# Gelu's half of the MLP product apart, table loads ahead of the waits, smaller local weights, the root on GpSimd, PSUM operands, and a new order of the queues

### What does this kernel compute?

```python
h = _layernorm(x, axis=-1) * (1 + ca) + sa
x = x + ga * _L0_attn_ref(h, ...)          # long + same-segment attention, fused
h = _layernorm(x, axis=-1) * (1 + cb) + sb
x = x + gb * _L0_ffn_ref(h, ...)           # two times _layer:

def _layer(x, wqkv, qs, ksc, wo, lg, lb, w1, b1, w2, b2):
    q, k, v = jnp.split(shift_token(x) @ wqkv, 3, axis=-1)       # 8 heads of 64
    q, k = rotary_xpos(l2norm(q) * qs, l2norm(k) * ksc)
    x = x + local_attention(q, k, v) @ wo                        # key in [query-64, query]
    h = shift_token(x)
    h = (h - mu) / jnp.sqrt(var + 1e-05) * lg + lb
    a, g = jnp.split(h @ w1 + b1, 2, axis=-1)                    # 341 hidden each
    return x + (a * jax.nn.gelu(g, approximate=False)) @ w2 + b2
```

### What does the change do?

The hidden product is split in two steps: "gg" makes Gelu's half in banks of its own, "ga" the other half; Gelu waits for "gg" alone and frees its banks when it ends. A table load is put in ScalarE's queue ahead of the first step that needs the other table, in front of its waits. The transposed local weights are packed in 320 columns (the third transpose overwrites the 64 zero columns), and the first product reads 192 columns for 256. GpSimd makes the first norm's root by a power of -0.5, without the Newton step; the sign and factor that this step left are taken out of the modulation. The later norms write the intermediate back in PSUM, so that the last step's second inputs lie there. The choice of the segment fuses a compare and a multiply. The cost model has new durations, charges TensorE 0.094 us for a change of tile shape and ScalarE 1.283 us for a table load, and WHEN and the period are other numbers, so every queue has another order.

```diff
-PERIOD_US = 115.2741
+PERIOD_US = 87.2397
...
-        op("ga", *v, on="pe", us=2.76, lag=0.2, after=[("f_h", b, 1 + l)],
-           opens=[("bank", "GA", *v, t) for t in range(HCH)] + [("gat", "GAT", *v), ("gel", "GELS", *v)], closes=[("HF", b, 1 + l)])
-        op("ga_gelu", *v, on="act", us=3.7, after=[("ga", *v)])
+        op("gg", *v, on="pe", us=1.38, lag=0.2, after=[("f_h", b, 1 + l)], opens=[("bank", "GG", *v, i) for i in range(2)],
+           closes=[("HF", b, 1 + l)])
+        op("ga", *v, on="pe", us=1.38, lag=0.2, after=[("f_h", b, 1 + l)], opens=[("bank", "GA", *v, i) for i in range(2)],
+           closes=[("HF", b, 1 + l)])
+        op("ga_gelu", *v, on="act", us=1.12, after=[("gg", *v)], opens=[("gel", "GELS", *v)], closes=[("GG", *v, i) for i in range(2)])
...
+            if on == "pe" and TILES.get(n[0]) != tile:
+                start = max(start, free[on] + DRAIN_US)
+            if on == "act" and TABLES.get(n[0], tables) != tables:
+                start = max(start, free[on] + TABLE_US)
...
+            def xrstd(b):
+                settle("xrstd", b)
+                pool.wait_ge(*done("stats", b))
+                if b >= 1:
+                    pool.wait_ge(*done("norm", b - 1))
+                pool.tensor_scalar(xve[:], xmv[:, :, 1], LN_EPS, None, ALU.add).then_inc(pow_step, 1)
+                pool.wait_ge(pow_step, POWS[("xrstd", b)])
+                pool.tensor_tensor(xrs[:], xve[:], minus_half[:, :].broadcast_to([P, NT]), ALU.pow).then_inc(end("xrstd", b), 1)
...
-                act.activation(PTs[:, slot("PTS", b, l, h)], bank("LT", b, l, h)[:, 0:3 * P], ACT.Copy).then_inc(end("lt_copy", b, l, h), 1)
+                act.activation(PTs[:, slot("PTS", b, l, h)], bank("LT", b, l, h)[:, 0:2 * P + WIN], ACT.Copy).then_inc(end("lt_copy", b, l, h), 1)
...
-                act.wait_ge(*done("ga", b, l))
...
+                act.wait_ge(*done("gg", b, l))
...
-                act.preload_act_table_set(EXP_TABLES)
...
+            loaded = EXP_TABLES
+            for _, n in PLAN:
+                if n[0] in steps:
+                    if table(n[0]) not in (None, loaded):
+                        loaded = table(n[0])
+                        act.preload_act_table_set(loaded)
+                    steps[n[0]](*n[1:])
...
-                dve.tensor_tensor(leq[:], lg, lmax[:].unsqueeze(2).broadcast_to([P, NT, NSEG]), ALU.is_ge).then_inc(hot_step, 1)
-                dve.wait_ge(hot_step, 4 * b + 2)
-                dve.tensor_tensor(lwt[:], leq[:], rev, ALU.mult).then_inc(hot_step, 1)
+                for t in range(NT):
+                    dve.scalar_tensor_tensor(out=lwt[:, t, :], in0=lg[:, t, :], scalar=lmax[:, t:t + 1], in1=rev[:, t, :],
+                                             op0=ALU.is_ge, op1=ALU.mult).then_inc(hot_step, 1)
...
-                    dve.scalar_tensor_tensor(out=hF[:, slot("HF", b, n)], in0=ln, scalar=-3.0, in1=xc, op0=ALU.add, op1=ALU.mult)\
+                    dve.scalar_tensor_tensor(out=hF[:, slot("HF", b, n)], in0=var, scalar=-3.0, in1=xc, op0=ALU.add, op1=ALU.mult)\
...
-                for k in range(3):
-                    ins = pe.transpose(bank("LT", b, l, h)[:, P * k:P * k + P], Pr[:, slot("PR", b, l, h), P * k:P * k + P], ident)
+                to, pr = bank("LT", b, l, h), Pr[:, slot("PR", b, l, h)]
+                for k, at in enumerate((0, P, P + WIN)):
+                    ins = pe.transpose(to[:, at:at + P], pr[:, P * k:P * k + P], ident)
...
-                            ins = pe.matmul(o, vv[:, 0, :], pp[:, 0:S], start=True, stop=False)
+                            ins = pe.matmul(o[:, 0:P + WIN], vv[:, 0, :], pp[:, 0:P + WIN], start=True, stop=True)
```

More of the change, by code:

```diff
@@ L170, in ops @@
         for k in range(2):
-            op("mparts", b, k, on="dve", us=0.75, after=[("s_max", b, p) for p in range(PAIRS // 2 * k, PAIRS // 2 * k + PAIRS // 2)]
+            op("mparts", b, k, on="dve", us=0.79, after=[("s_max", b, p) for p in range(PAIRS // 2 * k, PAIRS // 2 * k + PAIRS // 2)]
                + [("mturn", b - 1, k)])
@@ L231, in plan @@
     order = []
+    tile, tables = None, "exp"
     def place(kind, skip=()):
@@ L268, in plan @@
         on, us, lag, _, opens, closes = todo[n]
+        if on == "pe":
+            us, first_us = PRODUCT_US[n[0]]
+            us = CLOCK * (us + (first_us if TILES.get(n[0]) != tile or start > free[on] + 0.03 else 0))
+            tile = TILES.get(n[0])
+        elif on == "act":
+            tables = TABLES.get(n[0], tables)
         at[on] += 1
@@ new lines @@
+    "stats": {(): 117.829},
+    "xrstd": {(): 122.446},
+    "norm": {(): 136.618},
+    "xnt": {(): 138.861},
+    "h": {(): 141.244},
+    "xb": {(): 144.917},
+    "logit": {(): 171.32},
+    "hot": {(): 175.37},
+    "oht": {(): 179.131},
+    "oht_copy": {(): 180.923},
+    "oht_rows": {(): 184.138},
+    "qk": {(0,): 167.532, (1,): 162.077},
+    "qk_copy": {(0,): 170.133, (1,): 162.29},
+    "qk_split": {(0,): 181.235, (1,): 180.993},
+    "scatter": {(0,): 185.984, (1,): 182.035},
+    "sing": {(): 229.619},
@@ new lines @@
+    "sing_mask": {(): 230.586},
+    "v": {(): 225.49},
+    "v_copy": {(): 229.684},
+    "gather": {(0,): 208.46, (1,): 219.967},
+    "seg_rows": {(0,): 187.78, (1,): 226.64},
+    "s": {(0,): 199.113, (1,): 207.233, (2,): 214.59, (3,): 214.88, (4,): 216.23, (5,): 218.804, (6,): 219.212,
+        (7,): 222.363, (8,): 236.343, (9,): 238.755, (10,): 242.319, (11,): 244.094, (12,): 244.337, (13,): 245.645,
+        (14,): 248.615, (15,): 256.834},
+    "s_max": {(0,): 197.864, (1,): 214.657, (2,): 216.358, (3,): 216.562, (4,): 221.1, (5,): 222.633, (6,): 222.674,
+        (7,): 224.057, (8,): 238.751, (9,): 239.733, (10,): 242.648, (11,): 247.506, (12,): 248.223, (13,): 254.162,
+        (14,): 255.467, (15,): 257.673},
@@ new lines @@
+    "mparts": {(0,): 227.857, (1,): 258.406},
+    "mturn": {(0,): 233.091, (1,): 259.85},
+    "mturn_copy": {(0,): 237.971, (1,): 267.035},
+    "mload": {(0,): 250.517, (1,): 257.05},
+    "st": {(0,): 243.455, (1,): 250.18, (2,): 257.133, (3,): 258.28, (4,): 263.255, (5,): 263.662, (6,): 264.8,
+        (7,): 264.879, (8,): 266.459, (9,): 268.019, (10,): 271.858, (11,): 273.824, (12,): 275.847, (13,): 278.809,
+        (14,): 282.118, (15,): 282.475},
+    "st_exp": {(0,): 245.38, (1,): 249.525, (2,): 257.275, (3,): 259.998, (4,): 261.872, (5,): 263.39, (6,): 263.898,
+        (7,): 265.597, (8,): 267.329, (9,): 268.38, (10,): 270.212, (11,): 271.181, (12,): 272.581, (13,): 277.621,
+        (14,): 281.702, (15,): 282.336},
@@ new lines @@
+    "pv": {(0,): 258.123, (1,): 263.589, (2,): 264.811, (3,): 267.267, (4,): 273.514, (5,): 276.368, (6,): 282.389,
+        (7,): 286.302},
+    "pv_copy": {(0,): 262.516, (1,): 273.56, (2,): 272.671, (3,): 289.723},
+    "oq": {(0,): 292.504, (1,): 288.856},
+    "oq_norm": {(0,): 286.571, (1,): 285.809},
+    "ont": {(): 296.639},
+    "ont_copy": {(): 290.983},
+    "proj": {(): 297.223},
+    "proj_bias": {(): 298.395},
+    "fus": {(): 300.655},
+    "fus_x1": {(): 302.823},
+    "f_mean": {(0,): 301.97, (1,): 351.763, (2,): 400.016},
@@ new lines @@
+    "rot_cos": {(0, 0): 312.696, (0, 1): 313.115, (0, 2): 318.996, (0, 3): 320.548, (1, 0): 365.171, (1, 1): 365.69,
+        (1, 2): 366.252, (1, 3): 366.855},
+    "clamp": {(0,): 317.936, (1,): 369.76},
+    "rnorm": {(0,): 315.814, (1,): 369.893},
+    "rnorm_step": {(0,): 319.301, (1,): 370.922},
+    "rot_sum": {(0, 0): 314.201, (0, 1): 317.245, (0, 2): 320.839, (0, 3): 321.918, (1, 0): 365.332, (1, 1): 370.865,
+        (1, 2): 370.977, (1, 3): 371.966},
+    "turn": {(0, 0): 321.024, (0, 1): 318.864, (0, 2): 323.879, (0, 3): 324.96, (1, 0): 370.383, (1, 1): 374.341,
+        (1, 2): 375.718, (1, 3): 379.707},
@@ L420 @@
+    "ga": {(0,): 360.017, (1,): 409.386},
+    "ga_gelu": {(0,): 356.029, (1,): 411.003},
+    "ga_gate": {(0, 0): 358.669, (0, 1): 359.039, (0, 2): 359.999, (1, 0): 411.821, (1, 1): 413.048, (1, 2): 413.543},
+    "w2": {(0,): 361.973, (1,): 415.386},
+    "w2_y": {(0,): 361.558, (1,): 416.1},
+    "fin": {(): 437.115},
+    "out": {(): 448.412},
+    "out_copy": {(): 462.93},
+    "store": {(): 517.774},
 }
@@ L446 @@
         RSM[_n[1:]] = len(RSM) + 1
+    if _n[0] == "xrstd":
+        POWS[_n] = len(POWS) + 1
     if _n[0] == "f_h":
@@ L507, in build @@
         xmv = sb("xmv", [P, NT, 2])
-        xln, xrs, xr2 = (sb(n, [P, NT]) for n in ("xln", "xrs", "xr2"))
+        xve, xrs = (sb(n, [P, NT]) for n in ("xve", "xrs"))
+        minus_half = sb("minus_half", [P, 1])
         qk32 = sb("qk32", [P, 2, 2, S])
@@ L515, in build @@
         lmax = sb("lmax", [P, NT])
-        leq, lwt, onehot = (sb(n, [P, NT, NSEG]) for n in ("leq", "lwt", "onehot"))
+        lwt, onehot = (sb(n, [P, NT, NSEG]) for n in ("lwt", "onehot"))
         lsel = sb("lsel", [P, NT])
@@ L773, in _ @@
             act.wait_ge(fold_step, 20)
-            act.wait_ge(set_pool, 8)
+            act.wait_ge(set_pool, 9)
```

(68 more changed lines are left out.)

232 lines of the change are left out of this document (85 added, 147 removed), and 18 rows, old and new, of the table WHEN.

### What does the profiler show before the change?

The page is one execution under the profiler, slowest core; times in us unless marked ns, Lnnn a source line. Parts: engine busy times, 40 slices in busy tenths (PEclk is TensorE's granted clock), DMA queues, the critical chain, the costliest instruction groups (busy, mean ns, idle before and its releaser), DMA issues.

```text
span 3182.6 us, 62699 instructions
## 1 busy us (share of the span) xinstructions
PE 2648.7 (83%) x19213; PEld 1539.7 (48%) x19213; DVE 2218.5 (70%) x6133; ACT 2256.2 (71%) x5571; POOL 1118.6 (35%) x2060
## 2 busy tenths in 40 slices
PE   2688888888888888888888888888888888888876
PEld 2354455444445445545545445544445545445543
DVE  3566677777778877667777667876667776667753
ACT  0477777777777777777777777777777777777773
POOL 1133333343334334333333333433333333333331
PEclk7799999999999999999999999999999999999997
DMA  3111000111100011110011110011110011100000
GB/s 101 35 34 36 26 27 21 36 36 36 33 28 27 23 36 37 36 31 27 20 32 36 36 31 27 20 31 37 36 31 28 18 34 36 36 30 23 20 3 2
DMA packets 97415, 98.29 MB, mean 31 GB/s; under 512 B 7428, under 2 KB 83652, under 8 KB 96964
## 3 DMA queue, kind: packets, MB, share of 16 engines
q1 hardware_dynamic: 97092, 94.29, 9.5%
HBM read 59.62 MB, written 29.36 MB: 28 GB/s over the span
## 4 chain that ended last, share of the span: by engine, by line
PE 42%; ACT 21%; DVE 18%; issue 13%; POOL 2%; DMA 1%; SPq 1%; DVEq 0%; ACTq 0%; POOLq 0%
PE banks L1387 4%; PE banks L1420 4%; PE banks L1436 4%; PE banks L1447 3%; PE banks L1470 3%; ACT PT L823 3%; PE banks L1459 3%; PE banks L1299 3%; PE banks L1332 3%; PE banks L1410 3%; PE banks L1319 3%; DVE negm L1050 2%; PE banks L1412 2%; DVE rot L1144 2%; ACT gel L903 2%
## 5 line engine op out<-in xcount | busy, mean ns | idle before, releaser
L729 POOL TENSOR_SCALAR Pr<-Pr,rsum 128x128 f32<-128x128 f32 (+1 forms) x1024 | 395.3, 402 | 1073.8 <-DVE rsum L1175 1073.1
L1050 DVE TENSOR_REDUCE negm<-banks 128x4 f32<-128x1024 f32 x512 | 620.3, 1218 | 54.7 <-PE banks L1299 51.8
L823 ACT ACTIVATE PT<-banks 128x1024 f32<-128x1024 f32 x512 | 513.7, 1027 | 155.5 <-PE banks L1319 154.3
L761 POOL TENSOR_TENSOR rot<-qs,rope 128x256 f32<-128x256 f32 x512 | 390.9, 797 | 136.5 <-ACT qs L854 133.8
L1387 PE MATMUL banks<-fqkv,sh 128*128 128x512 f32 x768 | 377.8, 615 | 13.6 <-DVE rot L1144 8.8
L879 ACT ACTIVATE Pr<-Sm,nmx 128x128 f32<-128x128 f32 x512 | 203.8, 398 | 246.7 <-DVE nmx L1169 240.5
L1420 PE MATMUL banks<-con,Pr 128*128 128x128 f32 x1536 | 275.8, 289 | 40.3 <-POOL Pr L729 33.3
L748 POOL COPY sh<-yT 64x256 f32<-64x256 f32 x128 | 50.2, 393 | 731.2 <-DVE yT L1196 404.5
L1332 PE MATMUL banks<-PT,vaug 128*32 128x256 f32 x4096 | 288.7, 401 | 7.7 <-ACT PT L823 6.7
L1299 PE MATMUL banks<-KA,QA 56*128 56x256 bf16 x2048 | 214.7, 292 | 91.2 <-DMA KA<-scratch 28.4
L1319 PE MATMUL banks<-QA,KA 58*128 58x256 bf16 x2048 | 201.2, 282 | 88.4 <-ACT PT L823 62.4
(11 more groups left out here) (181 smaller groups left out, 5407.1 us busy)
## 6 DMA issues: line engine op xcount, KB each, us to landing
scratch<-parts SPq DMA_DIRECT2D x64, 384.0 KB, 2.8
QA<-scratch SPq DMA_DIRECT2D x128, 96.0 KB
KA<-scratch SPq DMA_DIRECT2D x128, 96.0 KB
QA<-scratch SPq DMA_DIRECT2D x128, 64.0 KB
KA<-scratch SPq DMA_DIRECT2D x128, 64.0 KB
xt<-x_dram SPq DMA_DIRECT2D x32, 128.0 KB, 2.8
QA<-scratch SPq DMA_DIRECT2D x128, 32.0 KB
KA<-scratch SPq DMA_DIRECT2D x128, 32.0 KB
```

What stands on the lines that cost most here:

```text
L729: ins = pool.tensor_scalar(v, v, rsum[:, s, t:t + 1], 1.0, ALU.mult, ALU.mult)
L761: ins = pool.tensor_tensor(r[:, :, hf * z:hf * z + hf], q[:, :, hf * (1 - z):hf * (1 - z) + hf], sn[:, :, hf * z:hf * z + hf].broadcast_to ...
L823: act.activation(PT[:, slot("P", b, p)], pair("ST", b, p), ACT.Exp).then_inc(end("st_exp", b, p), 1)
L1050: dve.tensor_reduce(negm[:, :, :, p], pair("S", b, p), AX.X, ALU.max, negate=True).then_inc(end("s_max", b, p), 1)
```

### What were the times without the change?

| | before |
|---|---|
| median of 3 runs (lowest to highest) | 3179.76 us (3176.21 to 3193.84) |
| the profiled execution's own time | 3184.37 us |
| its span | 3182.6 us |
| TensorE busy | 2648.7 us (83%) |
| TensorE weight loads (overlap) | 1539.7 us (48%) |
| VectorE busy | 2218.5 us (70%) |
| ScalarE busy | 2256.2 us (71%) |
| GpSimd busy | 1118.6 us (35%) |
| chain that ended last | PE 42%, ACT 21%, DVE 18%, issue 13%, POOL 2% |
| granted TensorE clock, mean | 0.94 |

### What was expected?

No engine is full: five queues in fixed order hand work to each other, so shorter steps and better order both count in part. Terms of 85, 29 and 6 us sum to 120, plus 20 for order: 3040 us, range 2920 to 3165.

### What happened to the run time?

Change in run time: -6.0%.

| | before | after |
|---|---|---|
| median of 3 runs (lowest to highest) | 3179.76 us (3176.21 to 3193.84) | 2990.39 us (2989.81 to 2995.06) |
| the profiled execution's own time | 3184.37 us | 2990.39 us |
| TensorE busy | 2648.7 us | 2510.4 us |
| span less TensorE busy | 533.9 us | 478.2 us |
| VectorE, ScalarE, GpSimd busy | 2218.5, 2256.2, 1118.6 us | 2153.4, 2234.4, 1143.9 us |

The ratio is 0.9398, 95% interval 0.9352 to 0.9445: 189 us less. TensorE's busy time fell by 138.3 us, more than its idle time (55.7 us), although its products are the same but for 64 columns of one group (that group gave 24.3 us of it). The page after shows the clock that goes with it (tenths of full speed, 40 slices).

The account below looks back on a forecast made before the run.

Parts of the forecast that it names:

- the parts that the forecast priced: Changed operations: Gelu and tables 85 us, smaller weights and root 29 us, VectorE 6 us; sum 120 us, without the order.
- Gelu and the tables: ScalarE's Gelu step and table loads: at most 255 us of latency, a third counted, 85 us.
- The first two steps: ScalarE: Gelu starts about 1.4 us earlier, 91 us; its table load, 82.1 us in all, runs during the wait.
- a third of 91 us: Gelu's earlier start on ScalarE, 64 x 1.4 = 91 us, of which a third was counted.
- The third step: ScalarE: the second table load, 82.1 us in all, moves to the next user of an exponential.
- Narrow weights: Smaller local weights: at most 40 us off ScalarE's copy and at most 42 us off TensorE's first product.
- the 29 us: Smaller weights and the root's 16 us off ScalarE, by the chain's shares: 0.42 x 42 + 0.21 x 56.
- PSUM operands, the fused choice and the root: VectorE: PSUM operands and fused form free 35 us, 6 on the chain; root takes some 16 us from ScalarE.
- Order: All queues put in another order by the plan; TensorE's 534 us of idle time leave room: 20 us.
- The late producer that the forecast feared: New order makes an engine wait, above all GpSimd; 2% new TensorE idle time gives 3240 us; slower 0.10.

Follow-up runs that it names:

- the small parts: Kernel before with the last norm step's inputs in PSUM, the first norm's root by GpSimd without Newton step, and the fused choice: 3151.61 us, ratio 0.9904.

### Why was the prediction right in direction and too small in size?

The forecast was 3040 us, 140 us less than before; 2990.4 us came, 189 us less, inside the range of 2920 to 3165 us. The main cause of the difference, and of about half the gain, is a part that the forecast didn't price: where the plan puts things in the PSUM banks (and with them in the other buffers). Built up from the kernel before in its old order:

| kernel | us (median) | step | ratio to before | step by the ratios |
|---|---|---|---|---|
| before (seven runs beside those of 3100 us) | 3186 | | | |
| + last norm step in PSUM, root on GpSimd, fused choice | 3152 | 34 | 0.9904 [0.9867, 0.9940] | 31 |
| + halves of the hidden product in banks of their own | 3100 | 52 | 0.9759 [0.9705, 0.9812] | 46 |
| + new cost model, halves as two steps (other banks handed out) | 3054 | 46 | 0.9636 [0.9578, 0.9694] | 39 |
| + Gelu waits for its half, later table load, 320 columns | 3007 | 47 | 0.9421 [0.9394, 0.9449] | 69 |
| + new order: the changed kernel | 2990 | 17 | 0.9398 [0.9352, 0.9445] | 7 |

The rows were measured at different times, and the kernel before varies: the intervals reach up to 0.006 to either side, 18 us, so a step is known to some 20 us. By this build-up the parts that the forecast priced made 98 to 107 us of its 140 us, and the banks 85 to 98 us. So it is partly luck that 3040 us came within 50 us of the result: an excess in the priced terms stood against a term left at nothing.

**Banks, in the forecast nothing, measured 85 to 98 us.** With the halves in banks of their own and no other edit, the kernel before went from 3186 to 3125.6 us, TensorE's busy time from 2648.7 to 2550.7 us and the mean clock from 0.94 to 0.975, while its idle time rose from 533.9 to 572.6 us. The plan then puts 2819 of 7424 uses of banks and buffers elsewhere, so this is a new hand-out and not only a matter of the two halves. A mean clock of 0.94 over 3182.6 us makes some 382 us at half clock, 0.975 over 3123.3 us some 156 us; half of the difference, by this estimate 113 us, could come back, and 98 us of TensorE's busy time did.

The trace of before prices this clock by itself. Its outputs (first and last start of the output copies in a stretch), with the windows of the same stretches behind them (us, TensorE busy, granted clock):

```profile
L911 ACT ACTIVATE osb<-banks x7: 384/384/384, 650.3 to 1203.4; 128x256 f32<-128x256 f32 x7
...
L911 ACT ACTIVATE osb<-banks x8: 384/384/384, 1297.4 to 1964.3; 128x256 f32<-128x256 f32 x8
```

```profile
640.00:1280.00 640.00, 546.22 (x4162) 0.99 0.10 32
1270.00:2000.00 730.00, 629.36 (x4611) 0.94 0.10 31
```

At a clock of 0.99 a batch takes 553.1 / 6 = 92.2 us, at 0.94 it takes 666.9 / 7 = 95.3 us, with the same instructions. With the banks alone changed it takes 92.5 us, here at 0.99:

```profile
L912 ACT ACTIVATE osb<-banks x7: 384/384/384, 727.0 to 1282.0; 128x256 f32<-128x256 f32 x7
```

So the banks' own step, 2.8 us per batch, is about as large as the clock's price, 3.1 us; no run held the clock fixed. The stop that the new banks shorten is the wait of the transposes that turn the rotated heads, most of it for VectorE's rotation: 80.6 us in all before, 64.7 us with the small parts alone (clock 0.945), 25.8 us with the banks alone (0.975) and with both (0.969). Between 200 and 2900 us of the trace of before, this wait is the longest stop close to 126 of 229 us at half clock; with the banks alone 58 us are left, and it is the longest stop close to none of them. Which bank or buffer shortens it stays open.

The step to the new cost model with the halves as two steps, 39 to 46 us, comes with other places for 3028 of 7552 uses. TensorE's idle time falls from 530.5 to 498.4 us in it, its busy time from 2568.2 to 2553.8 us. One wait shows it: an attention product behind Gelu waited 1.94 us for an exponential that stood behind the table load, and waits 1.06 us for a gate with the new hand-out. Over the kernel such waits of TensorE and its weight loads came to 147.4 us for exponentials before; the halves' own banks had raised them to 230.8 us, and the new hand-out makes 186.2 us of them (113.1 us for exponentials, 73.1 us for gates). So part of this step takes back what the halves' own banks had cost there. The changed kernel takes 621.3 / 7 = 88.8 us per batch:

```profile
L939 ACT ACTIVATE osb<-banks x8: 377/378/380, 643.9 to 1265.2; 128x256 f32<-128x256 f32 x8
```

The Trainium skill's page "TensorE: Matmul & The Clock Gate", section "Part 1: The HAM clock gate", says that a throttled clock is the default and that activity lifts it. This trace agrees: the granted clock is 0.50, that is 1.2 of 2.4 GHz, after a stretch in which TensorE worked 0.12 of 2 us. With the banks alone changed, a stretch of 0.33 of 2 us in the same place left it at 1.00.

**Gelu and the tables, forecast 85 us.** The forecast let Gelu start 1.4 us earlier, let its table load start to run during the wait for the product, moved the exponential's load to a later place, and counted a third of the sum. The first two steps failed. The load ran in that wait before, too: in one layer's MLP it ended at 1504.23 us and the product at 1504.47; in the other ScalarE was busy with copies until 1559.11, the load ended at 1560.40, and Gelu started 0.90 us behind the product's end without waiting for it. Gelu was idle for TensorE in 33 of 64 steps, for 19.5 us in all. And in the changed kernel Gelu's start follows the end of its table load, 0.3 or 0.5 us before the whole product ends, so it moved by 0.4 to 0.6 us and not by 1.4 us. With Gelu waiting for both halves the changed kernel takes 26 to 36 us more, nearly all of these 64 x 0.4 to 0.6 us: that a third of 91 us comes to the same is luck. The third step held, and more of it than a third: with the exponential's table right behind Gelu the kernel takes 47 to 58 us more, of 82 us, because three copies that TensorE needs then stand behind the load. The two weren't undone as a pair; with the narrow weights they make 47 to 69 us in the old order, so the single numbers don't add. The plan that knows of the first of these waits also moves 261 of 7552 uses; the table load alone moves none.

**Narrow weights, forecast some 26 us of the 29 us that they share with the root.** With 384 columns again, and everything else in its place, the changed kernel takes 16 to 25 us more. The term came near, by a smaller saving than it took: 28.5 us of the copy's and 24.3 us of the product's busy time, for 40 and 42 us at most.

**PSUM operands, the fused choice and the root, forecast 6 us and a share of the 29 us.** Alone they are worth 31 to 35 us, some of which can come from the 1550 of 7488 uses of banks and buffers that move with them. The shares of the chain undersized them: the norm stands in front of each layer's hidden product, which waited for it 64 times of 64, 60.8 us before and 50.3 us with these parts. The norm's 0.2 us less makes 13 us in 64 steps; the rest isn't shared out among the three.

**Order, forecast 20 us.** 7 to 17 us on top of all the parts, with ratios whose intervals overlap; on the old parts the same start times cost 124 us. The late producer that the forecast feared is real there, but it is ScalarE above all and GpSimd after it: products that wait for the copies of the turned heads stand idle 113.6 us for 3.4 us, those that wait for GpSimd 91.2 us for 44.8 us.

### What carries over to other kernels?

When buffers change, ask of each step behind them whose end frees its next buffer, and what stands in front of that step on its engine; a table load is a bad neighbour there. Compare a matmul group's mean time before and after: when an untouched product goes from 564 to 399 ns, look at the granted clock before the algebra, and price it from two stretches of the same trace. An order tuned for one set of parts tells nothing alone: test parts and order crosswise. Where a plan hands out the buffers, compare the hand-outs of two kernels before you credit a part: a few other durations moved 1550 of 7488 uses here.

### What was not expected of the hardware?

The same instructions are granted different clocks: side by side, the kernel before took 3145.58 us at a mean clock of 0.958 and 3190.89 us at 0.938, while the kernel with the old order, Gelu's wait, the table load and the wide weights of before took 3053.56 to 3054.03 us in four runs (0.972 to 0.976). Stops of the same length (1.95, 1.94 us) of the same product left the clock at 1.00 with the banks alone changed, and halved it with the small parts added.

VectorE's last norm step, with two inputs in SBUF, took 0.43 us while GpSimd did nothing and 0.85 us while GpSimd multiplied, in the timeline of before:

```profile
1501.07 0.43 DVE L1114 SCALAR_TENSOR_TENSOR hF<-lnF,xcF 128x256 f32<-128x256 f32 x1
...
1552.39 4.80 POOL L761 TENSOR_TENSOR rot<-qs,rope 128x256 f32<-128x256 f32 x6
...
1555.75 0.85 DVE L1114 SCALAR_TENSOR_TENSOR hF<-lnF,xcF 128x256 f32<-128x256 f32 x1
```

A table switch cost 1.28 us and hardly more: the load starts 0.01 us after the step before it ends, and when the inputs are there Gelu starts 0.02 us after the load (1559.12 + 1.28, Gelu at 1560.42). The Trainium skill's page "ScalarE: Activation LUTs", section "What ACT_TABLE_LOAD costs", gives about 1283 ns, as this trace does, and about 1380 ns of draining on top, which this trace doesn't show; here the measurement decides.
